# Layer 3's carry: the rate row on one partition, its product with the distances on PE, both exponentials ahead of the SiLU table

**Profile.** One profiled execution on the slowest core, in us unless ns is written; L12 is line 12 of the kernel. 1 busy time (PEld: TensorE's weight loads), 2 busy tenths in 40 slices (PEclk: granted clock), 3 DMA queues, 4 the chain that ended last, 5 costly groups with the idle time before them and its releaser, 6 DMA issues. The chain is left out here.

```text
span 54.6 us, 1019 instructions; the slowest of 8 cores (54.1 to 54.7 us)
## 1 busy us (share of the span) xinstructions
PE 47.0 (86%) x322; PEld 40.6 (74%) x322; DVE 44.7 (82%) x127; ACT 38.9 (71%) x75; POOL 27.0 (49%) x56
## 2 busy tenths in 40 slices
PE   2999899999999999999964578999998578999900
PEld 2999789999889888899944222999997357777700
DVE  3037899778999999988879999999999969999430
ACT  1719567949907999898707999889998798658000
POOL 4704894447889975903879560043029990000000
PEclk9999999999999999999998555555599999999999
DMA  0497988999999999999999999989510000000002
GB/s 0 140 193 140 228 246 256 289 309 327 289 311 352 327 292 319 348 351 288 340 340 318 354 324 342 348 300 324 204 54 12 0 0 0 0 0 0 0 0 96
DMA packets 3273, 11.42 MB, mean 209 GB/s; under 512 B 508, under 2 KB 1196, under 8 KB 2628
## 3 DMA queue, kind: packets, MB, share of 16 engines
q1 hardware_dynamic: 2980, 11.18, 65.1%
q10 hardware_dynamic: 288, 0.19, 1.7%
HBM read 11.23 MB, written 0.13 MB: 208 GB/s over the span
## 5 line engine op out<-in xcount | busy, mean ns | idle before, releaser
L958 PE MATMUL ps<-ones 128*128 128x128 f32 x64 | 11.4, 340 | 2.2 <-ACT t_tok L583 1.2
L958 PEld LDWEIGHTS ps<-ones 128*128 128x128 f32 x64 | 10.4, 247 | 2.6 <-ACT t_tok L583 1.4
L372 POOL TENSOR_SCALAR raw<-raw,w_inv 128x1024 f32<-128x1024 f32 (+1 forms) x5 | 5.2, 1044 | 7.7 <-DVE w_inv L680 4.3
L652 DVE TENSOR_TENSOR_SCAN back<-row,ps 128x255 f32<-128x255 f32 x12 | 7.5, 664 | 0.2 <-ACT row L530 0.2
L1003 PE MATMUL ps<-y,up_w 128*128 128x128 f32 x52 | 6.8, 282 | 0.0
L1003 PEld LDWEIGHTS ps<-y,up_w 128*128 128x128 f32 x52 | 6.1, 192 | 0.2
L1022 PE MATMUL ps<-dn_w,h 128*128 128x256 f32 x26 | 6.0, 382 | 0.0
L648 DVE TENSOR_TENSOR_SCAN mix<-ps,row 128x128 f32<-128x128 f32 x16 | 5.9, 405 | 0.0
L1022 PEld LDWEIGHTS ps<-dn_w,h 128*128 128x128 f32 x26 | 4.8, 190 | 0.6
L486 ACT ACTIVATE w_abs_out<-raw 128x1024 bf16<-128x1024 f32 (+2 forms) x4 | 4.6, 1156 | 0.3 <-DMA raw<-in_l_w 0.2
L994 PE MATMUL ps<-mix,wide 128*128 128x128 f32 x12 | 3.4, 384 | 0.0
(11 more groups left out here) (187 smaller groups left out, 117.6 us busy)
## 6 DMA issues: line engine op xcount, KB each, us to landing
gate_raw<-in_w_gate SPq DMA_DIRECT2D x2, 1024.0 KB, 24.8
raw<-in_l_w SPq DMA_DIRECT2D x2, 512.0 KB, 14.6
raw<-in_l_w SPq DMA_DIRECT2D x1, 1024.0 KB, 17.3
rows<-in_rows_in SPq DMA_DIRECT2D x1, 1024.0 KB, 20.9
lin_raw<-in_w_lin SPq DMA_DIRECT2D x1, 1024.0 KB, 27.2
up_w<-in_w_up SPq DMA_DIRECT2D x1, 688.0 KB, 7.7
dn_w<-in_w_dn SPq DMA_DIRECT2D x1, 640.0 KB, 10.6
up_w<-in_w_up SPq DMA_DIRECT2D x1, 512.0 KB, 9.3
```

Source lines behind the costliest of these rows:

```text
L372: nc.gpsimd.tensor_scalar(raw[i][:, part], raw[i][:, part], w_inv[:, i:i + 1], ROUND, ALU.mult, ALU.add).then_inc(w_round, 1)
L652: return nc.vector.tensor_tensor_scan(back[:, BACK_OF[l], c, k, 0:T - 1][:, ::-1], row[:, c, k, 1:T][:, ::-1], decay(l, c, T - 1), 0.0, AL ...
L958: nc.tensor.matmul(ps[:, bank, 0:P], ones[:], ones[:], start=True, stop=True)
```

**Old kernel.**

| | before |
|---|---|
| median of 3 runs | 56.93 us (56.09 to 57.07) |
| the profiled execution's own time | 56.46 us |
| its span, slowest core | 54.6 us (cores 54.1 to 54.7) |
| PE / PEld / VectorE / ScalarE / POOL busy | 47.0 / 40.6 / 44.7 / 38.9 / 27.0 us |
| loaded from HBM | 11.23 MB |

**Reference program.**

```python
# time-mixing ("cond") of every layer, then that layer's feed-forward; x is 4 x 256 x 256
def _bi_wkv(r, k, v, w, u, time_emb):
    tf = jax.nn.sigmoid(jnp.sum(time_emb, axis=-1))[:, None, None]
    decay = jnp.exp(-jnp.exp(w.astype(jnp.float32)))[None, :] * (0.5 + 0.5 * tf[:, :, 0])
    ek = jnp.exp(jnp.minimum(kf, 30.0))
    ekv = ek * vf
    def step(carry, x):
        ekv_t, ek_t = x
        a = a * decay + ekv_t
        b = b * decay + ek_t
    # scans forward (nf, df) and in reverse (nb, db)
    euk = jnp.exp(jnp.minimum(u.astype(jnp.float32)[None, None, :] + kf, 30.0))
    num = nf + nb - ekv + euk * vf
    den = df + db - ek + euk
    base = jax.nn.sigmoid(r.astype(jnp.float32)) * (num / jnp.maximum(den, 1e-08))
    return (base * (0.8 + 0.2 * tf)).astype(r.dtype)

x = x + _L0_ffn_ref(_L0_cond_ref(x, side, side, ...), ...)   # shared + top-2 of 8 experts, SiLU
x = x + _L1_ffn_ref(_L1_cond_ref(x, side, side, ...), ...)   # ternary weights, 256 -> 256
x = x + _L2_ffn_ref(_L2_cond_ref(x, side, side, ...), ...)   # ternary, 256 -> 1024 -> 256, SiLU, GELU, norm
x = x + _L3_ffn_ref(_L3_cond_ref(x, side, side, ...), ...)   # fp8, gated GELU, 256 -> 1024 -> 256
```

**Modification.** The rate `w` of layer 3 is no longer loaded repeated on 128 partitions. One row with `w` and the negated distances is loaded on one partition by ScalarE's queue behind `x_ch`; POOL caps `w` at 60 before its first product row, ScalarE takes the exponential, and PE forms the outer product with the distances in a free half of a PSUM bank, in place of two idle-filling matmuls. ScalarE then takes the exponential of that product and of the capped keys separately, before the SiLU table is loaded; POOL multiplies the two. The single exponential after the second logarithm table is gone. The two columns `age` and `not_first` move into `x_ch`.

```diff
@@ -66,6 +66,7 @@
 LOWEST = -3.0e38
 QMAX = 127.0
 LIMIT = 30.0
+W_LIMIT = 60.0
 FLOOR = 1e-8
 LN_FLOOR = float(np.log(FLOOR))
 LN_HALF = float(np.log(0.5))
@@ -90,7 +91,7 @@
     return range(b * PER_BANK, min(ROUTED, (b + 1) * PER_BANK))
 
 
-def build(nc, heads_in, k_own_in, k_rest_in, x_in, late_in, w_up, w_dn, w_dn_short, pick, l1_w, l2_w1, l2_w2, vec_in, rows_in,
+def build(nc, heads_in, k_own_in, k_rest_in, x_in, rates_in, late_in, w_up, w_dn, w_dn_short, pick, l1_w, l2_w1, l2_w2, vec_in, rows_in,
           w_gate, w_lin, out):
     with ExitStack() as ctx:
         def sb(name, shape, dt=F32):
@@ -106,9 +107,10 @@
         gamma = heads[:, WU + COND + EXPERTS:]
         k_own = sb("k_own", [P, CH, TOK])
         k_rest = sb("k_rest", [P, CH, REST])
-        x_ch = sb("x_ch", [P, CH * (TOK + EXPERTS)])
+        x_ch = sb("x_ch", [P, CH * (TOK + EXPERTS) + 2])
         xT = x_ch[:, 0:CH * TOK]
-        router = x_ch[:, CH * TOK:].rearrange("p (c e) -> p c e", c=CH)
+        age, not_first = (x_ch[:, CH * (TOK + EXPERTS) + i:CH * (TOK + EXPERTS) + i + 1] for i in range(2))
+        router = x_ch[:, CH * TOK:CH * (TOK + EXPERTS)].rearrange("p (c e) -> p c e", c=CH)
 
         wide = sb("wide", [P, 2 * CH - 1, P])
         idf = wide[:, CH - 1]
@@ -129,10 +131,9 @@
         lin_raw = sb("lin_raw", [P, HC, C])
 
 
-        late = sb("late", [P, 2 * C + 3])
-        late_k, late_rate = late[:, 0:C], late[:, C:2 * C]
-        minus_age, age, not_first = (late[:, 2 * C + i:2 * C + i + 1] for i in range(3))
-        late_arg = sb("late_arg", [P, C])
+        late_k = sb("late_k", [P, C])
+        rates = sb("rates", [1, C + P])
+        late_pow = sb("late_pow", [P, C])
         late_cap = sb("late_cap", [P, C])
         late_row = sb("late_row", [P, 2, C])
         late_dec = sb("late_dec", [P, 3])
@@ -209,6 +210,7 @@
 
         dec = ps[:, 6, 0:LAYERS * CH]
         total_ps = [ps[:, b, at:at + 1] for b, at in ((5, 500), (5, 501), (5, 502))]
+        late_ps = ps[:, 7, C:2 * C]
         carry_ps = ps[:, 5, 504:504 + 2 * CH]
         down_ps = ps[:, 7, 0:C]
 
@@ -237,8 +239,9 @@
         ident_done, zeros_done, turns_done, gamma_done, dn_zeroed = (
             sem(n) for n in ("ident_done", "zeros_done", "turns_done", "gamma_done", "dn_zeroed"))
         ld_w1b = sem("ld_w1b")
-        ld_late, late_rates, late_args, late_den, late_num, late_decs, carried = (
-            sem(n) for n in ("ld_late", "late_rates", "late_args", "late_den", "late_num", "late_decs", "carried"))
+        ld_late, ld_rates, rates_cap, rates_exp, late_powers, late_capped, late_exp, late_den, late_num, late_decs, carried = (
+            sem(n) for n in ("ld_late", "ld_rates", "rates_cap", "rates_exp", "late_powers", "late_capped", "late_exp",
+                             "late_den", "late_num", "late_decs", "carried"))
         ld_w = [sem(f"ld_w{i}") for i in range(3)]
         ld_gate = [sem(f"ld_gate{i}") for i in range(2)]
         dve_step, act_step, pool_step = sem("dve_step"), sem("act_step"), sem("pool_step")
@@ -298,7 +301,7 @@
                 sp.dma_start(up_w[:, at], w_up[:, at]).then_inc(ld_up[b], 16)
                 if b == 1:
                     sp.dma_start(pick_bits[:], pick).then_inc(ld_const, 16)
-                    sp.dma_start(late[:], late_in).then_inc(ld_late, 16)
+                    sp.dma_start(late_k[:], late_in).then_inc(ld_late, 16)
             sp.wait_ge(dn_zeroed, 1)
             sp.dma_start(dn_w[0:SHORT, UPT - 1], w_dn_short).then_inc(ld_dn[0], 16)
             for b in range(UP_BANKS):
@@ -392,6 +395,8 @@
             nc.gpsimd.memset(y_tok[1][:, C:C + 1], (C * L1_NORM_EPS) ** 0.5)
             nc.gpsimd.memset(y_tok[2][:, C:C + 1], (C * L2_EPS) ** 0.5)
             nc.gpsimd.memset(hid[:, HID:HID + 1], (HID * L2_EPS) ** 0.5).then_inc(memset_done, 1)
+            pool.wait_ge(ld_rates, 16)
+            nc.gpsimd.tensor_scalar(rates[:, 0:C], rates[:, 0:C], W_LIMIT, LOWEST, ALU.min, ALU.max).then_inc(rates_cap, 1)
             row_kv(0, k_own[:])
             cap_rest()
             cap_bonus(0)
@@ -406,13 +411,14 @@
 
             pool.wait_ge(decays, 1)
             link(nc.gpsimd.tensor_scalar(late_dec[:, 0:1], tf[:, 3:4], 0.5, 0.5, ALU.mult, ALU.add))
-            pool.wait_ge(ld_late, 16)
+            pool.wait_ge(ld_x, 16)
             link(nc.gpsimd.tensor_tensor(late_dec[:, 1:2], late_dec[:, 0:1], age, ALU.pow))
             nc.gpsimd.tensor_tensor(late_dec[:, 2:3], late_dec[:, 1:2], not_first, ALU.mult).then_inc(late_decs, 1)
-            nc.gpsimd.tensor_scalar(late_cap[:], late_k, LIMIT, LOWEST, ALU.min, ALU.max)
-            pool.wait_ge(late_rates, 1)
-            link(nc.gpsimd.tensor_scalar(late_arg[:], late_arg[:], minus_age, 0.0, ALU.mult, ALU.add))
-            nc.gpsimd.tensor_tensor(late_arg[:], late_arg[:], late_cap[:], ALU.add).then_inc(late_args, 1)
+            pool.wait_ge(ld_late, 16)
+            nc.gpsimd.tensor_scalar(late_cap[:], late_k[:], LIMIT, LOWEST, ALU.min, ALU.max).then_inc(late_capped, 1)
+            pool.wait_ge(late_powers, 1)
+            pool.wait_ge(late_exp, 1)
+            nc.gpsimd.tensor_tensor(late_row[:, 0], late_pow[:], late_cap[:], ALU.mult).then_inc(late_den, 1)
 
             pool.wait_ge(comb_split, 1)
             cap_bonus(2)
@@ -424,7 +430,7 @@
             add_bonus(1, 1, 5 * CH + 1)
             add_back(1, 1, 3, num1_sum)
             pool.wait_ge(late_den, 1)
-            nc.gpsimd.tensor_tensor(late_row[:, 1], late_row[:, 0], late_k, ALU.mult).then_inc(late_num, 1)
+            nc.gpsimd.tensor_tensor(late_row[:, 1], late_row[:, 0], late_k[:], ALU.mult).then_inc(late_num, 1)
             ternary(0)
             pool.wait_ge(sumsq, 1)
 
@@ -515,6 +521,7 @@
             nc.scalar.dma_start(heads[:], heads_in).then_inc(ld_heads, 16)
             tables_of(LN_EXP)
             nc.scalar.dma_start(x_ch[:], x_in).then_inc(ld_x, 16)
+            nc.scalar.dma_start(rates[:], rates_in).then_inc(ld_rates, 16)
             act_e.wait_ge(ld_heads, 16)
             nc.scalar.activation(dec0[:, 0], wu[:, 0], ACT.Exp).then_inc(act_step, 1)
             act_e.wait_ge(cond_sum, 1)
@@ -526,6 +533,8 @@
             act_e.wait_ge(k_min, 1)
             nc.scalar.activation(row[:, :, 0, 0:TOK], k_min_own[:], ACT.Exp).then_inc(ek_ready, 1)
             bonus_of(0)
+            act_e.wait_ge(rates_cap, 1)
+            nc.scalar.activation(rates[:, 0:C], rates[:, 0:C], ACT.Exp).then_inc(rates_exp, 1)
             act_e.wait_ge(k_min_r, 1)
             nc.scalar.activation(row[:, :, 0, TOK:], k_min_rest[:], ACT.Exp).then_inc(ek_ready, 1)
             act_e.wait_ge(ld_x, 16)
@@ -552,8 +561,9 @@
             act_e.wait_ge(best, 1)
             nc.scalar.activation(top[:, 3:4], top8[:, 0, 0:1], ACT.Exp, scale=-1.0,
                                  bias=top8[:, 0, 1:2]).then_inc(share, 1)
-            act_e.wait_ge(ld_late, 16)
-            nc.scalar.activation(late_arg[:], late_rate, ACT.Exp).then_inc(late_rates, 1)
+            nc.scalar.activation(late_pow[:], late_ps, ACT.Exp).then_inc(late_powers, 1)
+            act_e.wait_ge(late_capped, 1)
+            nc.scalar.activation(late_cap[:], late_cap[:], ACT.Exp).then_inc(late_exp, 1)
             tables_of(SILU)
             act_e.wait_ge(up_done, 1)
             nc.scalar.activation(h[:, 0:SHARED].rearrange("p k t -> p (k t)"), ps[:, 0, 0:SHARED * TOK],
@@ -568,8 +578,6 @@
             tables_of(LN_EXP)
             act_e.wait_ge(den_sum, 2)
             recip(mix[:, 1:3, :, 0], mix[:, 1:3, :, 0])
-            act_e.wait_ge(late_args, 1)
-            nc.scalar.activation(late_row[:, 0], late_arg[:], ACT.Exp).then_inc(late_den, 1)
             tables_of(GELU)
             weights_abs(1)
 
@@ -1028,14 +1036,15 @@
                                  wide[:, CH - 1 - c:2 * CH - 1 - c].rearrange("p a n -> p (a n)"), start=(c == 0),
                                  stop=False)
 
-            for signal, value, count in ((ones_set, 1, 9), (decays, 1, 2)):
-                pe.wait_ge(signal, value)
-                warm(count)
+            pe.wait_ge(ones_set, 1)
+            warm(9)
 
             pe.wait_ge(ident_done, 1)
             for c in range(CH):
                 pe.wait_ge(forward, c + 1)
                 nc.tensor.matmul(den0_ps[:, c], idf, mix[:, 0, c, 0], start=True, stop=False)
+            pe.wait_ge(rates_exp, 1)
+            nc.tensor.matmul(late_ps, rates[:, C:], rates[:, 0:C], start=True, stop=True)
             pe.wait_ge(bonus_cap, 1)
             for c in range(CH):
                 nc.tensor.matmul(den0_ps[:, c], idf, bonus[:, 0, c, 0], start=False, stop=False)
@@ -1231,7 +1240,7 @@
     gamma = a["L1_ffn_gamma"].reshape(CH, P).T
     iota = repeat(np.arange(EXPERTS, dtype=np.float32))
     ages = np.arange(P, dtype=np.float32).reshape(P, 1)
-    late = np.concatenate([repeat(a[f"L{LAYERS - 1}_cond_w"]), -np.maximum(ages, 1), ages, np.minimum(ages, 1)], 1)
```

(5 more changed lines are left out.)

**After the run.** The edit cost 6.6% of the run time.

| | before | after |
|---|---|---|
| median of 10 runs | 56.47 us (56.09 to 57.15) | 60.3 us (59.69 to 61.12) |
| ratio, 95% interval | | 1.066 (1.059 to 1.072) |
| the profiled execution's own time | 56.46 us | 60.48 us |
| its span, slowest core | 54.6 us | 58.7 us |
| its spans over the cores | 54.1 to 54.7 us | 54.1 to 58.7 us |

The kernel became 3.8 us slower. I had forecast 56.7 us with a range up to 57.4. Each time given is the median over all runs of a kernel, while a ratio, and a median called "by the ratio's rule", leaves out the runs that a slow state of the chip had lengthened.

The account below looks back on a forecast made before the run. Bound by the order of short jobs at POOL's first product and ScalarE's tanh ending layer 0, not by one engine. About 0.4 us won, 0.2 lost: 0.2 faster in 56.9, so 56.7 us, range 56.0 to 57.4.

Parts of the forecast that it names:

- lands near 4.2 to 4.4: Start of layer 0: rate row, issued behind the x tile; after a 0.4 us cap POOL's product starts near 4.75, not 4.30.
- PE idle of 0.66 us: Ahead of layer 0's second down group: PE waits, supposedly for weights; was to take up most of the 0.4 to 0.5 lateness.
- VectorE idle of 0.88 us: End of layer 0: VectorE waits for ScalarE's tanh; these 0.88 us were to cover VectorE's own lateness.
- the 0.45 us that I had put in: Layer 0: predicted lateness of 0.4 to 0.5 us from POOL's first product starting near 4.75 in place of 4.30.
- 0.4 us of gain: End of layer 0: tanh 0.4 to 0.5 us earlier, of which layer 1's gates let at most 0.4 through.
- the freed ScalarE job: Ahead of layer 0's tanh: the late exponential between two table loads goes, 0.40 us of ScalarE.
- the lighter queue: Long load queue: about 130 of the late tile's 257.5 KB go, so later weights land some 0.4 us sooner.
- fit into idle time: The new matmul and both exponentials were to fill idle time, adding nothing to the sum.
- the strongest way to the slower side: Rate row lands a microsecond later than x, POOL starts at 5.7, PE's idle is overrun: 57.6 us; slower by over 2%: 0.12.

**Why the prediction was wrong.**

- **The main cause of the loss is the wait that POOL got in front of its first product, on a load of 1.5 KB.** With nothing but that load, the wait and the cap added to the kernel before, it took 60.0 us (56.6 without); the whole change took 60.3. With the cap moved behind POOL's second product, and its exponential and matmul later too, the changed kernel took 57.6. The load is in that run as well, so it is the wait and not the load.
- **The step that failed first: the row "lands near 4.2 to 4.4", so the product starts near 4.75 us in place of 4.30.** I took the landing from the load in front of it on the same queue, and that from one core: over the eight cores before, that load took 2.8 to 5.1 us, and I used 3.0. In the 32 core traces of four kernels with the wait in front, the cap starts between 3.98 and 7.40 us, at 5.8 in the middle. The metric is the slowest of eight cores, and in each of the four kernels one core had it at 6.5 us or later. I summed with about the best case. In the slowest core of the changed kernel the product started at 7.30 us, 3.05 later than in that core before; 2.4 of this is the wait, the rest are keys that landed later.
- **The step that wasn't there at all: PE's clock.** While POOL waits, PE has little to do, and the granted clock falls from 1.00 to 0.50 (1.2 GHz) as the sums of layer 0 begin. Two cores of one run, whose rows were capped at 5.79 and 5.76 us, reached layer 0's `y` at 11.34 us with the clock whole and at 12.87 with it halved. In the slowest core of the changed kernel, where the weight loads ran at half their rate, this added 1.88 us to the 3.05. Seven more matmuls, which kept PE busy through the wait, brought the changed kernel with its two dropped matmuls back from 60.1 to 59.1 us; 2.5 us of loss stayed. The Trainium skill, "TensorE: Matmul & The Clock Gate", in its part on the clock gate, has the same two levels and says that a PE that stood idle goes on at the lower one; the trace of the kernel before with the wait alone agrees in its slowest core, with 2.69 us of idle ahead of windows at 0.86 and then 0.50, while another of its cores kept 1.00 after 2.11 us of idle.
- **In two cores the clock cost over 3 us with hardly a wait.** In one, POOL's product waited for the exponentials and not for the row, and `y` came 8.48 us behind it where it took 5.09 before; the next core is alike (8.36). Their weight loads ran at half rate from the first sum on. Why PE's clock didn't rise there stays open.
- **That a PE idle of 0.66 us and a VectorE idle of 0.88 us further on would take most of the delay up: missed by the size.** The slowest core was 4.93 us late at layer 0's `y` and still 4.34 late at layer 1's tanh (28.21 against 23.87 us). The slack took up 0.6 us. By that it would have done for the 0.45 us that I had put in. Nor does every core have it: before, this PE idle is in the core that I read and in none of the seven others, and the VectorE idle is 0.88, 0.66 and 0.19 us in three cores and nothing in five.
- **That 0.4 us of gain come through from the freed ScalarE job and the lighter queue: measured at 0.0 in the one core that can show it.** In core 4, where the row came in time, the tanh starts at 23.31 us (23.55 before), after 0.19 us of idle that PE's last down product ends. Yet VectorE starts the gating at 23.98 (23.95 before), since its own last scan began at 23.66 (23.46 before); it had not waited for the tanh in this core before either. That core ends at 54.1 us, with 54.2 before.
- **The two idle-filling matmuls that the change drops don't decide the kernel's time:** 1.000 times the time when only they are taken out of the kernel before, 60.3 us at the median (60.1 by the ratio's rule) when only they are put back into the changed one. Single cores differ: with them back, the rate row's matmul loads its weights in 0.29 to 0.32 us in all eight cores of the trace, without them in 0.50 in three, and one of these three ends at 55.1 in place of 58.3 us. But then a core with a late row is the slowest.
- **What was right:** the two exponentials and the new matmul fit into idle time in the core with an early row, which loses nothing, and the late row was named as the strongest way to the slower side. That way was priced at 57.6 us, with a landing one microsecond later than x and no clock in it, and its chance was put at 0.12.
- **Open:** why the row takes so long. It is issued last on its queue while the big weight loads begin on the other, and no run moved its issue. The Trainium skill, "DMA: Bandwidth & Descriptors", "Queues, rings and completion order", says that each DMA engine serves the queues in turn, a whole packet at a time, and that a copy need not be spread over all 16. If the row went to few engines, it would by that rule hang on their backlog. The trace counts two packets more on that queue (290 for 288), and nothing here shows which engines took them. Open too is a rest of 0.6 us (1.011 times the time before) with the cap, the exponential and the matmul all taken off the path to layer 0's `y`. The new matmul, 0.62 us of PE in a stretch without idle, is its likely cause and not a shown one.

**What to carry to other kernels.**

A small load isn't an early load. Before an engine that works in order is made to wait on it, take its landing from the slowest core and the worst trace and not from the load in front of it, and put the wait behind all work that others need from that engine. When a wait starves PE ahead of a dense stretch, add the price of that stretch at half the clock: here it was 1.5 to 1.9 us on top of a wait of 2.4. And when the spans of the cores spread after a change (54.1 to 58.7 us, 54.1 to 54.7 before), compare a fast core with a slow one of the same run first; most of the answer is in that pair.

**What was not expected of the hardware.**

- The landing of one 1.5 KB row, issued at 1.63 us, varied: POOL could begin on it between 3.98 and 7.40 us, depending on core and kernel, while a 137 KB tile issued just ahead of it landed 3.1 to 4.4 us after its issue in the eight cores of the changed kernel.
- In core 0 after, the granted clock reads 1.00 in all windows from 5 to 13 us, while each pair of weight loads takes 0.55 us, as in windows at 0.50 in core 5, and 0.30 at full rate. Early in a span the durations tell PE's clock, and the column may not.
- The clock alone can cost over 3 us: in core 2 after, POOL's first product started at 4.93 us, only 0.32 later than in that core before, but PE's clock had not risen by its first sums (0.93 us for four loads) and stayed low until about 13.6 us. In the kernel before, three cores were as slow at their first sums (0.97 us) and had full rate by 7.3 us. Core 2 ended at 58.3 us against 54.2. In the same core with the two idle-filling matmuls back, and the cap at 5.03 us, the clock rose in time and the core ended at 55.1.
- A matmul with one row of weights and 256 columns holds PE for 0.62 us in float32, 0.33 of them as idle behind its weight load. At the lower clock it was 1.15 us, from 6.73 to 7.88 us in core 2 after.
